# Routed rows carry their weights, and GpSimd's transfers add half of the returned rows

### What is the reference?

```python
logits = h @ router_weight.T                     # h = layernorm(x), 32 experts
topv, topi = top_k(softmax(logits), 4)
topv = topv / sum(topv)
# each token: its 4 experts (256 -> 96 -> 256), weighted by topv
out = einsum('te,etf,efh->th', combine, silu(h @ w_gate) * (h @ w_up), w_down)
shared = silu(h @ sw_gate) * (h @ sw_up) @ sw_down          # inner width 512
x = x + out + sigmoid(h @ sgate_w) * shared
```

### What was edited?

The four weights of a token are computed block by block during the attention (for the last two blocks behind it) and travel behind its row in `sent`, between the experts' names and the places, so a row grows from 264 to 268 words. With each loaded tile VectorE picks the weight and the place that belong to the tile's expert, and it multiplies by the weight where it copied from PSUM before. Behind the experts SyncE loads only the first two of a token's four returned rows; GpSimd then issues a transfer that adds the other two onto them in SBUF, and VectorE adds the two sums and the residual. ScalarE has no part in this any more. The ring of `picked` has five places of 1024 words in place of four of 2048, and the first group behind the experts has no folds.

```diff
...
-ROW = D + 2 * TOP
+ROW = D + 3 * TOP
 RING = 6
...
     DOWNS = 4
-    YR = 4
+    YR = 5
     FIRST_MIXED = 3
...
         w_dn = arena[0:F, 0:EXPERTS * D].rearrange("f (e d) -> f e d", e=EXPERTS)
-        picked = [arena[:, 2048 * n:2048 * n + 2048].rearrange("p (t k d) -> p t k d", t=2, k=TOP)
+        picked = [arena[:, 1024 * n:1024 * n + 1024].rearrange("p (t k d) -> p t k d", t=2, k=TOP // 2)
                   for n in range(YR)]
...
-        TURNS = ((0, 0, 0, 2), (1, 1, 1, 2), (1, 1, 1, 2), (1, 1, 1, 1))
+        TURNS = ((0, 0, 0, 0), (1, 2, 1, 2), (1, 1, 1, 2), (1, 1, 1, 2))
         assert len(TURNS) == groups - BEHIND and sum(map(sum, TURNS)) == tiles // 2
...
                 wait(sp, "pick_step", i - YR + 1)
-                sp.dma_start(picked[i % YR], returned_v[:, 2 * i:2 * i + 2, :, :]) \
+                sp.dma_start(picked[i % YR], returned_v[:, 2 * i:2 * i + 2, 0:TOP // 2, :]) \
                     .then_inc(picked_in[i % YR], 16)
...
                 wait(pool, "named_ready", b + 1)
+                wait(pool, "weights_ready", b + 1)
                 wait(pool, "slot_ready", b + 1)
...
                         in_=down_e[u][:, s, :], in_offset=None).then_inc(down_sent[u], 16)
+
+            for i in range(tiles // 2):
+                pool.wait_ge(picked_in[i % YR], 16 * (i // YR + 1))
+                pool.dma_start(picked[i % YR], returned_v[:, 2 * i:2 * i + 2, TOP // 2:TOP, :], accum_op=ALU.add) \
+                    .then_inc(added_in[i % YR], 16)
...
                                ACT.Identity, bias=one[:, :]).then_inc(S["named_ready"], 1)
+
+            def top_exps(b, count):
+
+                wait(act, "top_diff_ready", b + count)
+                act.activation(top_exp[:, b % 2:b % 2 + count, :, :], top_exp[:, b % 2:b % 2 + count, :, :], ACT.Exp) \
+                    .then_inc(S["top_exp_ready"], count)
...
                     inverse_roots(n)
+                if there(n - 4) and n - 4 < blocks - LATE_WEIGHTS:
+                    top_exps(n - 4, 1)
                 if n == blocks:
...
-            split_hn_hi(2)
-            act.wait_ge(S["route_dve"], MARK["diffs"])
-            act.activation(combine[:, :, :], top_diff[:, :, :], ACT.Exp).then_inc(S["route_act"], 1)
+            top_exps(blocks - LATE_WEIGHTS, LATE_WEIGHTS)
+            wait(act, "logits_ready", blocks)
             act.activation(gate_den[:, GATED:tiles], logits[:, GATED:tiles, EXPERTS], ACT.Exp, scale=-1.0) \
                 .then_inc(S["route_act"], 1)
+            split_hn_hi(2)
...
-            def weight(i):
-
-                act.wait_ge(picked_in[i % YR], 16 * (i // YR + 1))
-                for j in range(2):
-                    for k in range(TOP):
-                        row = picked[i % YR][:, j, k, :]
-                        last = act.activation(row, row, ACT.Identity, scale=combine[:, 2 * i + j, k:k + 1])
-                last.then_inc(S["weighted"], 1)
-
-            stored, scaled = 0, 0
+            stored = 0
             for g in range(BEHIND, groups):
...
                         split_hn_hi(g + 2)
-                    while scaled < weighed_by(g, f):
-                        weight(scaled)
-                        scaled += 1
                     if f == FB - 2:
...
+            def weights_sum(b, count):
+                wait(dve, "top_exp_ready", b + count)
+                wait(dve, "weights_ready", b)
+                dve.tensor_reduce(top_sum[:, b % 2:b % 2 + count, :], top_exp[:, b % 2:b % 2 + count, :, :], AXIS.X,
+                                  ALU.add).then_inc(S["top_sum_ready"], count)
+
+            def weights_inverse(b, count):
+
+                wait(dve, "top_sum_ready", b + count)
+                dve.reciprocal(top_sum[:, b % 2:b % 2 + count, :], top_sum[:, b % 2:b % 2 + count, :]) \
+                    .then_inc(S["top_inv_ready"], count)
+
+            def weights(b, count):
+
+                wait(dve, "top_inv_ready", b + count)
+                for v in range(b, b + count):
+                    dve.tensor_tensor(rows[:, v % RING, :, D + TOP:D + 2 * TOP], top_exp[:, v % 2, :, :],
+                                      top_sum[:, v % 2, :].unsqueeze(2).broadcast_to([P, 2, TOP]),
+                                      ALU.mult).then_inc(S["weights_ready"], 1)
+
             for n in range(-2, blocks + 5):
...
                         .then_inc(S["pos_read"], 1)
+                if there(n - 5) and n - 5 < blocks - LATE_WEIGHTS:
+                    weights_inverse(n - 5, 1)
                 if there(n - 4):
...
                     for j in range(2):
-                        last = dve.max(top_val[:, 2 * b + j, :], logits[:, 2 * b + j, 0:EXPERTS])
+                        last = dve.max(top_val[b % 2][:, j, :], logits[:, 2 * b + j, 0:EXPERTS])
                     last.then_inc(S["top_val_ready"], 1)
...
                     for j in range(2):
-                        last = dve.max_index(top_idx[b % 2][:, j, :], top_val[:, 2 * b + j, :],
+                        last = dve.max_index(top_idx[b % 2][:, j, :], top_val[b % 2][:, j, :],
                                              logits[:, 2 * b + j, 0:EXPERTS])
                     last.then_inc(S["top_idx_ready"], 1)
+                    wait(dve, "weights_ready", b - 1)
+                    dve.tensor_tensor(top_exp[:, b % 2, :, :], top_val[b % 2][:, :, 0:TOP],
+                                      top_val[b % 2][:, :, 0:1].broadcast_to([P, 2, TOP]), ALU.subtract) \
+                        .then_inc(S["top_diff_ready"], 1)
                 if there(n - 2):
...
                                           ALU.add).then_inc(S["slot_ready"], 1)
+                if there(n - 5) and n - 5 < blocks - LATE_WEIGHTS:
+                    weights(n - 5, 1)
                 if there(n - 2):
...
                                       ALU.subtract), "padded")
+            weights_sum(blocks - LATE_WEIGHTS, LATE_WEIGHTS)
+            weights_inverse(blocks - LATE_WEIGHTS, LATE_WEIGHTS)
             split_hn_lo(2)
-            made_by(dve.tensor_tensor(top_diff[:, :, :], top_val[:, :, 0:TOP],
-                                      top_val[:, :, 0:1].broadcast_to([P, tiles, TOP]), ALU.subtract),
-                    "diffs")
+            weights(blocks - LATE_WEIGHTS, LATE_WEIGHTS)
             wide, narrow = slice(0, whole_tiles), slice(whole_tiles, columns)
...
                 wait(dve, "worked_psum", worked(pair))
-                dve.tensor_copy(down_e[u].rearrange("p s d -> p (s d)"), down_banks[pair % 2][:, :]) \
-                    .then_inc(S["down_ready"], 1)
+                wait(dve, "back_to_ready", pair // 2 + 1)
+                for s in range(2):
+                    last = dve.tensor_scalar(down_e[u][:, s, :], down_banks[pair % 2][:, D * s:D * s + D],
+                                             back_to[:, pair // 2 % 4, 2 * (pair % 2) + s, 0:1], None, ALU.mult)
+                last.then_inc(S["down_ready"], 1)
...
                         dve.wait_ge(tile_in[u + v], 16 * tile_loads(2 * half + v))
-                    wait(dve, "meant_no_ready", half)
+                    wait(dve, "meant_both_ready", half)
                     dve.tensor_tensor(meant[:, :, :], meta[:, :, 0:TOP],
...
                     wait(dve, "back_ready", half)
-                    dve.tensor_tensor(meant_no[:, :, :], meant[:, :, :], meta[:, :, TOP:2 * TOP],
-                                      ALU.mult).then_inc(S["meant_no_ready"], 1)
+                    dve.tensor_tensor(meant_both[:, :, :, :],
+                                      meant[:, :, :].unsqueeze(2).broadcast_to([P, 4, 2, TOP]),
+                                      meta[:, :, TOP:3 * TOP].rearrange("p a (w k) -> p a w k", w=2),
+                                      ALU.mult).then_inc(S["meant_both_ready"], 1)
                 if step == 2:
-                    wait(dve, "meant_no_ready", half + 1)
-                    dve.tensor_reduce(back_to[:, :], meant_no[:, :, :], AXIS.X, ALU.add) \
+                    wait(dve, "meant_both_ready", half + 1)
+                    dve.tensor_reduce(back_to[:, half % 4, :, :], meant_both[:, :, :, :], AXIS.X, ALU.add) \
                         .then_inc(S["back_to_ready"], 1)
...
                     wait(dve, "back_to_ready", half + 1)
-                    dve.tensor_tensor(back[:, first:first + 4], back_to[:, :],
+                    dve.tensor_tensor(back[:, first:first + 4], back_to[:, half % 4, :, 1],
                                       slot_no[:, first:first + 4], ALU.max) \
...
                 wait(dve, "shared_added", GT * g)
-                wait(dve, "weighted", i + 1)
+                dve.wait_ge(added_in[i % YR], 16 * (i // YR + 1))
                 rows_t = picked[i % YR]
-                dve.tensor_tensor(rows_t[:, :, 0:2, :], rows_t[:, :, 0:2, :], rows_t[:, :, 2:4, :], ALU.add) \
-                    .then_inc(S["fold_step"], 1)
-                wait(dve, "fold_step", 2 * i + 1)
```

(39 more changed lines are left out.)

### What does the profiler show before the change?

One profiled execution on the slowest core, in us unless ns is written; L12 is line 12 of the kernel. 1 busy time (PEld: TensorE's weight loads), 2 busy tenths in 40 slices (PEclk: granted clock), 3 DMA queues, 4 the chain that ended last, 5 costly groups with the idle time before them and its releaser, 6 DMA issues.

```text
span 524.5 us, 13329 instructions
## 1 busy us (share of the span) xinstructions
PE 506.1 (96%) x3949; PEld 429.7 (82%) x3949; DVE 348.2 (66%) x1071; ACT 330.8 (63%) x828; POOL 280.9 (54%) x462
## 2 busy tenths in 40 slices
PE   7999999999999999998999999999899999989996
PEld 7999999999998888887877787777688777868784
DVE  5557888988877668533555555656555655288997
ACT  5777677777776342125665667665667652199994
POOL 2000688888888888840465666666666667300000
PEclk9999999999999999999999999999999999999998
DMA  6466577667553258434566666565665652489994
GB/s 203 145 206 199 194 230 236 202 216 228 181 189 120 94 156 232 146 104 109 145 178 171 187 185 183 170 193 168 184 181 175 191 172 101 165 337 337 319 339 167
DMA packets 65956, 100.16 MB, mean 191 GB/s; under 512 B 9856, under 2 KB 52864, under 8 KB 65792
## 3 DMA queue, kind: packets, MB, share of 16 engines
q1 hardware_dynamic: 48976, 60.22, 39.6%
q0 software_dynamic: 12672, 35.14, 18.4%
q10 hardware_dynamic: 4240, 3.97, 2.4%
HBM read 55.64 MB, written 43.65 MB: 189 GB/s over the span
## 4 chain that ended last, share of the span: by engine, by line
PE 47%; SPq 20%; POOL 8%; issue 7%; ACT 6%; DMA 6%; DVE 4%; POOLq 0%; ACTq 0%; DVEq 0%
PE bank L797 21%; SPq L410 10%; SPq L402 6%; ACT arena L756 6%; POOL sent L473 5%; PE bank L1089 5%; PE bank L1117 3%; SPq L412 3%; PE bank L975 3%; PE bank L1006 3%; PE bank L992 3%; DMA arena<-returned 2%; PE bank L1061 2%; PE bank L1085 2%; DMA loaded<-sent 2%
## 5 line engine op out<-in xcount | busy, mean ns | idle before, releaser
L506 POOL DMA_INDIRECT returned<-arena,back x136 | 130.7, 961 | 91.8 <-DVE back L1591 52.4
L473 POOL DMA_INDIRECT sent<-rows,slot x128 | 131.6, 1028 | 78.8 <-DVE slot L1331 51.6
L1089 PE MATMUL bank<-w_gu,arena 128*128 x416 | 83.6, 338 | 2.0 <-ACT arena L684 2.0
L1547 DVE TENSOR_TENSOR arena<-bank,arena 128x192 f32<-128x192 f32 x68 | 24.2, 356 | 67.7 <-ACT arena L690 67.7
L690 ACT ACTIVATE arena<-bank 128x192 f32<-128x192 f32 x68 | 22.4, 330 | 73.3 <-PE bank L1117 63.8
L1089 PEld LDWEIGHTS bank<-w_gu,arena 128*128 128x128 f32 x416 | 65.7, 189 | 2.6 <-issue 2.4
L712 ACT COPY hnt<-w_gu 128x384 f32 x128 | 55.6, 510 | 0.0
L756 ACT ACTIVATE arena<-arena,combine 128x256 f32<-128x256 f32 x128 | 52.6, 505 | 3.7 <-DMA arena<-returned 3.6
L797 PE MATMUL bank<-hnt_rounded,ws_hi 128*128 128x512 f32 x160 | 49.6, 402 | 0.3 <-DVE act_t L1231 0.2
L1562 DVE COPY arena<-bank 128x512 f32<-128x512 f32 x68 | 46.3, 682 | 3.8 <-PE bank L1117 3.7
L797 PE MATMUL bank<-w_hi_all,att_split 128*128 128x256 f32 x256 | 48.6, 292 | 0.0
(11 more groups left out here) (210 smaller groups left out, 1086.5 us busy)
## 6 DMA issues: line engine op xcount, KB each, us to landing
arena<-returned SPq DMA_DIRECT2D x16, 1024.0 KB, 6.3
loaded<-sent SPq DMA_DIRECT2D x104, 132.0 KB
w_gu<-w_gate_up SPq DMA_DIRECT2D x32, 192.0 KB
sent<-rows SPq DMA_DIRECT2D x4, 1056.0 KB, 6.1
loaded<-sent SPq DMA_DIRECT2D x128, 33.0 KB
resid<-x SPq DMA_DIRECT2D x16, 256.0 KB
att_plain<-ctx_t SPq DMA_DIRECT2D x16, 256.0 KB, 4.0
out<-resid ACTq DMA_DIRECT2D x7, 512.0 KB, 4.2
```

Of the source, the lines that this page charges most:

```text
L473: pool.indirect_dma_start(out=sent, out_offset=bass.IndirectOffsetOnAxis(ap=slot[:, 2 * b + j, k:k + 1], axis=0), in_=rows[:, u, j, :], in ...
L506: pool.indirect_dma_start(out=returned, out_offset=bass.IndirectOffsetOnAxis(ap=back[:, t:t + 1], axis=0), in_=down_e[u][:, s, :], in_offs ...
L1089: last = pe.matmul(view[:, s, :], rows_t[:, s, c, :], w_gu[:, c, bass.ds(e[s - 2 + len(e)], 1), :] .rearrange("p e f -> p (e f)"), start=( ...
```

### How long did it take before?

| | us |
|---|---|
| median of 3 runs | 525.87 (523.53 to 525.95) |
| profiled execution, its own time | 526.31 |
| its span in the profile | 524.5 |
| TensorE busy | 506.1 (96%) |
| VectorE busy | 348.2 (66%) |
| ScalarE busy | 330.8 (63%) |
| GpSimd busy | 280.9 (54%) |
| transfers | 100.16 MB, mean 191 GB/s |

### Faster or slower?

Slower: a run takes 1.4% more time than it did.

| | before | changed |
|---|---|---|
| median, 10 runs of each | 525.04 us (523.39 to 526.73) | 533.0 us (528.07 to 534.39) |
| profiled execution, its own time | 526.31 us | 533.64 us |
| its span | 524.5 us | 531.9 us |

The ratio is 1.0143, 95% interval 1.0111 to 1.0176: the change costs about 8 us. Of all runs told here one took over 1.5% longer than the fastest of its kernel (521.82 us, in the first experiment), and the ratios leave it out. TensorE's busy time hardly moves (506.1 to 504.7 us) and ScalarE's falls from 330.8 to 281.2 us, as it should with the weighting gone.

A forecast was written before the change was run, and what follows sets the result against it. The prediction took TensorE to set the end once weightings and folds no longer held it up: 6 to 8 us won, less about 1 us for the additions, gives 5 to 7 us, about 519.5 us; predicted 519 us, range 512 to 534.

The forecast's parts named there:

- What bounds the stretch: Behind the experts: with weightings and wide fold gone, TensorE sets the end at the plain transfer price, engines needing about 59 us.
- ScalarE's weightings (52.6 us) and VectorE's folds (19.5 us): Behind the experts: 128 weightings and the wide fold that waits for them, in a stretch of 70.5 us; both leave.
- the 16 matmuls missing between 460 and 475 us: Behind the experts: 51 matmuls in 15 us where 67 fit, at 0.22 us each 3.6 us to win.
- The gain without the accumulations: Behind the experts: 3.6 us of missing matmuls and about 3 us of last-window waits; 5 to 7 us after added costs.
- The costs beside the experts: VectorE's two scalings for one copy: 0 to 1 us on the path; the weights in each block: 0 to 1 us more.
- the price of an accumulated byte: Transfers behind the experts: engines need about 59 us at the plain price, 70 us at 1.5 times, 82 us at twice.
- the strongest way to a slower kernel: Behind the experts: accumulated byte costs nearly twice a plain one, last fold waits for its transfer; about 533 us, slower 0.33.
- its two cases: Behind the experts: plain price with TensorE setting the end, about 519 us, or nearly twice that price, about 533 us.
- A longer ring: Follow-up rival, returned rows' ring: five places too short, so loads start late; eight give 520 to 526 us; no chance given.
- each step takes two transfers in a row: Follow-up rival, behind the experts: two transfers per step, one issued by GpSimd, cost the time; 530 to 534 us; no chance given.

The follow-up runs named there:

- the first experiment: The changed kernel with GpSimd's second transfer overwriting the two loaded rows instead of adding to them: 517.16 us, ratio 0.9849 to the kernel before.

### Why was the prediction wrong?

**The main cause.** The kernel went from 525.04 to 533.0 us because a transfer that adds onto its destination costs the DMA engines nearly twice a plain one, and the stretch behind the experts, where the returned rows are loaded and summed, had no room for that. The accumulations took 45.6 us of all 16 engines for 8.39 MB, 5.43 us for a MB, and the plain loads beside them 2.85. With the stores the queues summed to 81 us in the last 77.9 us, VectorE's folds waited 32.2 us for accumulations to land, and TensorE 8.9 us for products that stand behind folds in VectorE's order. With the same second transfers overwriting instead of adding, on the same queue and with the same waits, 8.39 MB took 23.2 us and the kernel 517.16 us. With one row in four accumulated it took 527.31 us, and with the accumulations alone undone (all four rows loaded plainly, the rest of the change kept) 517.39 us. The accumulating transfers also go in more packets, 4352 for 2304; an estimate from the kernels with two and with one row in four accumulated puts that at 3.6 of the 22.4 us between adding and overwriting.

A mechanism that fits is that the destination is read as well as the source, so that two bytes are read for each one written. The runs show the price and not the reads themselves. The Trainium skill, page "Collectives: The Full Stack", section "The bandwidth ceiling: the fold count and why AG ≠ RS ≠ AR", says it of a reduction between cores: "it's slower because the add needs **two source reads**", and gives 1.93 for the measured ratio. Carried over to this kernel, that would make an accumulating transfer cost just under twice a plain one; the traces agree in the price, with 1.90 for a byte beside plain loads and 1.96 (5.43 over 2.77) against the same queue without the addition.

**What bounds the stretch: right before, wrong after.** The prediction read ScalarE's weightings (52.6 us) and VectorE's folds (19.5 us) as what TensorE waited for, and let TensorE, nearly full, set the end once they were gone. With the accumulations undone alone TensorE was indeed busy 14.85 to 15.00 us of each 15 from 460 to 505 us, and the kernel took 517.39 us; but VectorE, with the whole fold to do, was busy 14.6 to 14.7 us of each 15 as well. In the changed kernel TensorE had 11.41 and 10.86 us busy in two windows of 15.

The prediction priced the 16 matmuls missing between 460 and 475 us of the kernel before at 3.6 us. The sum holds, but only 1.85 us of it is one wait of TensorE; the rest is matmuls right behind that wait, where the granted clock (the third figure from the end) is 0.75 and 0.68, so that TensorE ran at 1.2 in place of 2.4 GHz for part of the time (the second figure is TensorE's busy us, with its matmuls in brackets):

```profile
466.00:469.00 3.00, 1.82 (x9) 1.17 (x7) 2.93 (x5) 3.00 (x9) 0.00 (x0) 1.00 0.50 115
469.00:472.00 3.00, 2.32 (x7) 1.91 (x8) 2.93 (x5) 3.00 (x9) 0.00 (x0) 0.75 1.01 399
472.00:475.00 3.00, 3.00 (x10) 2.35 (x10) 2.93 (x5) 3.00 (x8) 0.00 (x0) 0.68 1.07 402
```

**The gain without the accumulations: right.** Forecast were 5 to 7 us won; with the accumulations undone the rest of the change won 7.7 us by the medians (525.06 to 517.39) and 5.4 by the ratio of the runs, with 2.4 to 8.3 inside its interval, so the runs do not tell the forecast from a little more.

**The costs beside the experts: right.** VectorE's two scalings take 475 ns each for one copy of 681, 0.27 us more for each pair of tiles, where 0.2 was estimated. TensorE was busy 49.12 us of 50 there, before 48.54. The loads of returned rows began at 451.1 us and not at 453.9, so in these profiles neither the scaling nor the carried weights delayed them. Up to 2 us had been allowed for both.

**The step that failed: the price of an accumulated byte, and with it what sets the end.** The sum that gave about 519 us put nothing down for the addition in the transfers: it took the plain price ("at the plain price the engines need about 59 us, and TensorE still sets the end"), with no row that showed an accumulating transfer. Beside it stood 70 us for a price 1.5 times the plain one and 82 us for twice. Measured were 1.90 times and 81 us, and accumulations, not TensorE, set the end: the last one landed at 526.19 us, and the last fold began at 526.29. The prediction had named this outcome as the strongest way to a slower kernel, at about 533 us, and gave a slower kernel the chance 0.33; what failed is which of its two cases it built the forecast on.

The question that would have turned it was how much dearer the byte may be. An estimate from the kernel before: from the first load of returned rows at 453.9 us to the start of TensorE's last matmul at 518.9 there were 65 us for the transfers. The stores (11.2 us) and the half of the rows still loaded plainly (8.39 MB at 2.75 us) take 34 of them, so the other 8.39 MB could cost about 1.3 times the plain price before the kernel gained nothing. The prediction's own 70 us at 1.5 times was already beyond that, and it said itself that the destination is read too.

**Two rivals that fell.** A longer ring did nothing: with eight places in place of five the kernel took 531.85 us, and an accumulation took 21.2 us to land in place of 10.3. Nor was it that each step takes two transfers in a row, or GpSimd's queue: both remained when the second transfer overwrote instead of adding, and that took 517.16 us.

### What carries over to other kernels?

An addition moved into the transfers was paid here in DMA time at nearly twice the price of the bytes, so work out the queues' share of the stretch first: the DMA share was already 0.91 to 0.93 before the change. VectorE did the same additions within 517.39 us, though with 14.6 to 14.7 us of each 15 busy it had little room left. When a change hands work to a third unit, ask at what price per byte or column that unit becomes the bottleneck, and judge the chance of that price; if the break-even is near the plain price, the forecast is not "faster". And a change of two parts can lose on one what it wins on the other: with the weights carried and the rows loaded plainly the kernel was 5 to 8 us faster than before, and accumulating lost 13 to 16.

### What did the runs show that was not expected?

- Issuing one accumulating transfer kept GpSimd busy 1197 ns (median), the same transfer without the addition 711 ns. GpSimd was idle for 50.1 us waiting for loads in that stretch, so little of it can have reached the end; this was not tried alone.
- The plain transfer on GpSimd's queue went in 2304 packets, the accumulating one of the same bytes in 4352.
- The stores waited as well: one of ScalarE's 512 KB took 14.8 us to land in the changed kernel (median), 4.2 us before, though its queue's total stayed at 11.2 us of all engines.
- In the changed kernel and in all four variants of it the loads of returned rows began 3 to 7 us earlier (446.7 to 451.1 us) than in the one profile of the kernel before (453.9), with more work in VectorE beside the experts. Why was not tried, and part of it may be the spread between executions.
